# Small work and one low part from VectorE to GpSimd, a new order, and pair 2's rows centred ahead of the first mask

### What is the reference?

```python
x = x + tanh(g_xattn) * attention(layernorm(x), ctx, ctx)    # 16 heads of 16, causal, 64 tokens
h = layernorm(x)
combine = top-4 of softmax(h @ w_router), normalised         # 16 experts of 128
moe = sum_e combine_e * (silu(h @ w_gate[e]) * (h @ w_up[e])) @ w_down[e]
shared = (silu(h @ sh_gate) * (h @ sh_up)) @ sh_down         # 704 wide
x = x + tanh(g_ffn) * (moe + sigmoid(h @ sh_expert_gate) * shared)
```

### Which lines change?

For pairs 2 and 3 the product that ScalarE takes as bias when it centres (minus mean times root) moves from VectorE to GpSimd, in the first layernorm; in the second for pairs 0, 2 and 3 (pair 1 stays on VectorE). The low part of pair 0's turned rows is made on GpSimd (from `x2t` instead of PSUM), as those of pairs 2 and 3 were. GpSimd also makes the gate_up low part of chunk 4. All lists of `ORDER` are new; of these the part up to 30 us is shown, where pair 2 is centred first by ScalarE after pair 1's turned copies and TensorE turns its queries ahead of `project:0`. `WARM` is unchanged.

```diff
...
     "PE":
-        "value0:1 value1:1 project:0 queries:2 route:0 score:2 project:1 weigh:0 gate_up:0 route:1 gate_up:1 "
-        "gate_up:2 weigh:1 turn0:2 turn1:2 queries:3 value0:2 value1:2 gate_up:3 gate_up:4 down:0 score:3 "
+        "value0:1 value1:1 queries:2 project:0 score:2 route:0 project:1 gate_up:0 weigh:0 route:1 gate_up:1 "
+        "gate_up:2 weigh:1 turn0:2 turn1:2 value0:2 queries:3 value1:2 gate_up:3 gate_up:4 gate_up:5 score:3 "
...
     "Pool":
-        "root1:1 shift0:0 shift1:0 pack:0 shift0:1 shift1:1 pack:1 root2:0 root1:2 root1:3 root2:1 pack:2 "
-        "weights:0 weights:1 shift0:2 shift1:2 weights:2 weights:3 weights:4 weights:5 weights:6 root2:2 "
+        "pack:0 root1:1 shift0:0 shift1:0 shift0:1 pack:1 shift1:1 root1:2 center1:2 root2:0 center2:0 "
+        "root2:1 hidden_in:0 weights:0 root1:3 weights:1 center1:3 shift0:2 shift1:2 pack:2 weights:2 "
...
     "ACT":
-        "flatten:0 keys:0 query_copy:0 flatten:1 gates:0 keys:1 query_copy:1 exp0:0 weights:0 exp1:0 "
-        "turned0:0 weights:1 turned1:0 exp0:1 exp1:1 turned0:1 turned1:1 weights:2 center2:0 hidden_in:0 "
-        "center1:2 query_copy:2 center2:1 route_exp:0 hidden_in:1 weights:3 divide:0 weights:4 weigh:0 "
+        "flatten:0 keys:0 query_copy:0 flatten:1 keys:1 query_copy:1 weights:0 exp0:0 weights:1 gates:0 "
+        "exp1:0 turned0:0 turned1:0 exp0:1 exp1:1 turned0:1 turned1:1 center1:2 weights:2 center2:0 "
+        "query_copy:2 hidden_in:0 center2:1 weights:3 hidden_in:1 route_exp:0 weights:4 divide:0 center1:3 "
...
     "DVE":
-        "norm1:0 center1:0 keys:0 norm1:1 mask0:0 center1:1 mask1:0 mask0:1 mask1:1 scale0:0 norm1:2 scale1:0 "
-        "gates:0 residual:0 norm1:3 center2:0 scale0:1 scale1:1 center1:2 center1:3 residual:1 hidden_in:0 "
-        "weights:1 center2:1 choose:0 mask0:2 combine:0 hidden_in:1 mask1:2 weights:2 choose:1 weights:4 "
+        "norm1:0 center1:0 keys:0 norm1:1 center1:1 mask0:0 mask1:0 mask0:1 mask1:1 norm1:2 scale0:0 scale1:0 "
+        "residual:0 weights:1 scale0:1 scale1:1 gates:0 residual:1 norm1:3 center2:1 mask0:2 choose:0 "
+        "hidden_in:1 combine:0 mask1:2 weights:2 choose:1 weights:5 combine:1 gated:0 gated:1 gated:2 lo:0 "
...
-LO_ON_POOL = (0,3,6,9)
+LO_ON_POOL = (0, 3, 4, 6, 9)
 HIDDEN_LO_ON_POOL = ()
 
 MADE_KEYS = (0, 1)
 KEYS_ON_BOTH = (0,)
 CENTER_ON_ACT = (2, 3)
+
+ROWS_ON_DVE = (1,)
+SHIFT2_ON_DVE = (1,)
 
 
 WARM = {"start": 9, "keys": (0, 4), "queries": (2, 0), "score": (0, 1), "turn1": (0, 1), "value1": (0, 5),
@@ -365,9 +367,9 @@
             [sem(f"{n}{half}") for half in range(2)] for n in (
                 "scored", "masked", "maxed", "shifted", "probs_made", "probs_turned", "turned_copied",
                 "valued", "inv_made", "scaled"))
-        x2_made = sem("x2_made")
-        norm2_step, root2_made, shift2_made, x2_normed, x2_turned, x2t_made, x2t_lo_made = (sem(n) for n in (
-            "norm2_step", "root2_made", "shift2_made", "x2_normed", "x2_turned", "x2t_made", "x2t_lo_made"))
+        x2_made, shift2_pool = sem("x2_made"), sem("shift2_pool")
+        norm2_step, root2_made, shift2_made, x2_normed, x2_turned, x2t_made, x2t_lo_made, x2t_lo_pool = (sem(n) for n in (
+            "norm2_step", "root2_made", "shift2_made", "x2_normed", "x2_turned", "x2t_made", "x2t_lo_made", "x2t_lo_pool"))
         routed, logits_copied, top_made, route_step, exps_made, combine_step, combined = (
             sem(n) for n in ("routed", "logits_copied", "top_made", "route_step", "exps_made",
                              "combine_step", "combined"))
@@ -388,6 +390,12 @@
             if n < TAIL:
                 return [(GROUP_PAIRS - 1, slice(0, len(STEPS[n][1]) * GROUP))]
             return [(p, slice(p * PAIR, (p + 1) * PAIR)) for p in range(GROUP_PAIRS)]
+
+        def wait_rows(eng, p):
+
+            on_dve = sum(m in ROWS_ON_DVE for m in range(p + 1))
+            after(eng, x2t_lo_made, on_dve)
+            after(eng, x2t_lo_pool, p + 1 - on_dve)
 
         def wait_lo(eng, i):
 
@@ -566,6 +574,12 @@
                 nc.gpsimd.tensor_tensor(spread_[:, p:p + 1], spread_[:, p:p + 1], minus_half[:, :], ALU.pow)\
                     .then_inc(made, 1)
 
+            def minus_mean(out, moments_, spread_, made, p):
+
+                pool.wait_ge(root1_made if made is shift1_made else root2_made, p + 1)
+                nc.gpsimd.tensor_scalar(out[:, p:p + 1], moments_[:, p, 0:1], spread_[:, p:p + 1], -1.0,
+                                        ALU.mult, ALU.mult).then_inc(made, 1)
+
             def shift(p, half):
                 part = slice(8 * half, 8 * half + 8)
 
@@ -607,7 +621,7 @@
                 where = slice(p * PAIR, (p + 1) * PAIR)
                 nc.gpsimd.tensor_tensor(x2t_lo[:, :, where], x2t[:, :, :],
                                         x2t_hi[:, :, where].bitcast(f32), ALU.subtract)\
-                    .then_inc(x2t_lo_made, 1)
+                    .then_inc(x2t_lo_pool, 1)
 
             def add_shared():
 
@@ -623,15 +637,19 @@
                     pack(n)
                 if step == "root1":
                     root(rstd, root1_made, norm1_step, n)
+                if step == "center1" and n in CENTER_ON_ACT:
+                    minus_mean(shift1, moments, rstd, shift1_made, n)
                 if step == "root2":
                     root(rstd2, root2_made, norm2_step, n)
+                if step == "center2" and n not in SHIFT2_ON_DVE:
+                    minus_mean(shift2, moments2, rstd2, shift2_pool, n)
                 if step in ("shift0", "shift1"):
                     shift(n, int(step[-1]))
                 if step == "weigh":
                     weigh(n)
                 if step == "weights":
                     weights_lo(n)
-                if step == "hidden_in" and n >= GROUP_PAIRS:
+                if step == "hidden_in" and n not in ROWS_ON_DVE:
                     hidden_in(n)
                 if step == "lo" and n in HIDDEN_LO_ON_POOL:
                     hidden_lo(n)
@@ -676,7 +694,8 @@
 
             def center2(p):
 
-                sc.wait_ge(shift2_made, p + 1)
+                same = sum((m in SHIFT2_ON_DVE) == (p in SHIFT2_ON_DVE) for m in range(p + 1))
+                sc.wait_ge(shift2_made if p in SHIFT2_ON_DVE else shift2_pool, same)
                 after(sc, x2_turned, p)
                 nc.scalar.activation(x2_norm[:, :], resid[:, p, :], ACT.Identity,
                                      bias=shift2[:, p:p + 1], scale=rstd2[:, p:p + 1]).then_inc(x2_normed, 1)
@@ -699,6 +718,8 @@
 
                 sc.wait_ge(x2_turned, p + 1)
                 after(sc, routed, p)
+                if p > 0 and p - 1 not in ROWS_ON_DVE:
+                    sc.wait_ge(x2t_lo_pool, sum(m not in ROWS_ON_DVE for m in range(p)))
                 where = slice(p * PAIR, (p + 1) * PAIR)
                 nc.scalar.activation(x2t[:, :, :], banks(p)["x2"], ACT.Copy)
                 nc.scalar.activation(x2t_hi[:, :, where], banks(p)["x2"], ACT.Copy).then_inc(x2t_made, 1)
@@ -823,12 +844,6 @@
                 nc.vector.tensor_scalar(spread_[:, p:p + 1], moments_[:, p, 1:2], EPS, None, ALU.add)\
                     .then_inc(step, 1)
 
-            def shift(p):
-
-                ve.wait_ge(root1_made, p + 1)
-                nc.vector.tensor_scalar(shift1[:, p:p + 1], moments[:, p, 0:1], rstd[:, p:p + 1], -1.0,
-                                        ALU.mult, ALU.mult).then_inc(shift1_made, 1)
-
             def center1(p):
 
                 ve.wait_ge(root1_made, p + 1)
@@ -999,11 +1014,8 @@
                     norm(resid[:, n, :], stats, moments, rstd, norm1_step, n)
                 if step == "keys" and n in KEYS_ON_BOTH:
                     keys(n)
-                if step == "center1":
-                    if n in CENTER_ON_ACT:
-                        shift(n)
-                    else:
-                        center1(n)
+                if step == "center1" and n not in CENTER_ON_ACT:
+                    center1(n)
                 if step == "gates":
                     ve.wait_ge(tanh_made, 1)
                     nc.vector.tensor_scalar(half_tanh[:, :], gate_tanh[:, 1:2], 0.5, None, ALU.mult)\
@@ -1014,9 +1026,9 @@
                     scale(n, int(step[-1]))
                 if step == "residual":
                     residual(n)
-                if step == "center2":
+                if step == "center2" and n in SHIFT2_ON_DVE:
                     center2(n)
-                if step == "hidden_in" and n < GROUP_PAIRS:
+                if step == "hidden_in" and n in ROWS_ON_DVE:
                     hidden_in(n)
                 if step == "choose":
                     choose(n)
@@ -1087,7 +1099,7 @@
                 before = bank_user_before(p)
                 te.wait_ge(probs_made[half], p + 1)
                 if before is not None and half == 1:
-                    te.wait_ge(x2t_lo_made, before + 1)
+                    wait_rows(te, before)
```

(6 more changed lines are left out.)

### What does the profiler show before the change?

How to read it: one execution, slowest core, us unless ns; L and a number is a source line. 1 busy time by engine, 2 the same in 40 slices (tenths; PEclk the granted TensorE clock), 3 DMA queues, 4 the chain that set the end, 5 groups by cost and what they waited for, 6 DMA issues and landing times.

```text
span 135.2 us, 2694 instructions; the slowest of 8 cores (133.0 to 135.2 us)
## 1 busy us (share of the span) xinstructions
PE 126.0 (93%) x949; PEld 106.7 (79%) x949; DVE 97.5 (72%) x253; ACT 69.4 (51%) x152; POOL 66.7 (49%) x82
## 2 busy tenths in 40 slices
PE   6797988989899979999999999999999999999992
PEld 2243656789797959889888899889888999999991
DVE  2258798898996899869756928567989553474992
ACT  4156977687957595595118344356251442224420
POOL 4243754969866923392068202989973534220000
PEclk9999999999999999999999999999999999999999
DMA  3888897940145997200139999900030000000112
GB/s 48 206 271 280 151 275 193 246 154 7 15 164 190 293 290 270 111 7 5 51 117 147 124 185 343 255 24 0 5 124 32 0 2 0 5 0 0 38 42 78
DMA packets 7789, 16.05 MB, mean 119 GB/s; under 512 B 1152, under 2 KB 3424, under 8 KB 7776
## 3 DMA queue, kind: packets, MB, share of 16 engines
q1 hardware_dynamic: 7488, 15.34, 43.2%
q10 hardware_dynamic: 288, 0.54, 1.4%
HBM read 15.32 MB, written 0.56 MB: 117 GB/s over the span
## 4 chain that ended last, share of the span: by engine, by line
PE 79%; DVE 7%; ACT 4%; issue 4%; DMA 3%; POOL 1%; DVEq 0%; ACTq 0%; POOLq 0%
PE ffn_ps L1039 13%; PE ffn_ps L1041 13%; PE ffn_ps L1040 13%; PE att_ps L1039 9%; PE att_ps L1041 9%; PE att_ps L1040 9%; DMA v_raw<-in_values 3%; PE att_ps L1078 3%; DVE scores L856 3%; PE att_ps L1106 2%; PE att_ps L1127 1%; DVE row_max L860 1%; PE ffn_ps L1217 1%; PE att_ps L1056 1%; PE ffn_ps L1106 1%
## 5 line engine op out<-in xcount | busy, mean ns | idle before, releaser
L589 POOL TENSOR_TENSOR act<-act,spread 128x512 f32<-128x512 f32 (+1 forms) x20 | 23.2, 1172 | 33.5 <-DVE act L959 26.3
L1039 PE MATMUL ffn_ps<-x2t_hi,w_hi 128*128 128x256 f32 (+1 forms) x86 | 27.4, 319 | 0.1
L1041 PE MATMUL ffn_ps<-x2t_hi,wgu_lo 128*128 128x256 f32 (+1 forms) x86 | 26.9, 313 | 0.0
L1040 PE MATMUL ffn_ps<-x2t_lo,w_hi 128*128 128x256 f32 (+1 forms) x86 | 26.9, 313 | 0.0
L759 ACT ACTIVATE act<-ffn_ps 128x256 f32<-128x256 f32 (+2 forms) x24 | 10.8, 453 | 18.0 <-PE ffn_ps L1041 12.6
L735 ACT ACTIVATE w_hi<-raw 128x768 fp32r<-128x768 f32 x21 | 17.5, 840 | 4.4 <-PE att_ps L1041 4.4
L423 DVE TENSOR_TENSOR h_lo<-act,h_hi 128x512 fp32r<-128x512 f32 (+1 forms) x20 | 14.8, 763 | 5.4 <-ACT h_hi L770 5.4
L955 DVE SCALAR_TENSOR_TENSOR act<-act,ffn_ps 128x256 f32<-128x256 f32 (+2 forms) x24 | 12.1, 503 | 8.2 <-ACT act L759 8.2
L597 POOL TENSOR_TENSOR wd_lo<-raw,w_hi 128x256 fp32r<-128x256 f32 (+1 forms) x22 | 17.8, 831 | 0.2 <-ACT w_hi L735 0.2
L770 ACT ACTIVATE h_hi<-act 128x512 fp32r<-128x512 f32 (+2 forms) x22 | 10.9, 520 | 12.8 <-POOL act L589 12.5
L1039 PEld LDWEIGHTS ffn_ps<-x2t_hi,w_hi 128*128 128x128 f32 x86 | 16.2, 188 | 1.1 <-issue 0.2
(11 more groups left out here) (147 smaller groups left out, 271.7 us busy)
## 6 DMA issues: line engine op xcount, KB each, us to landing
raw<-in_weights SPq DMA_DIRECT2D x21, 384.0 KB, 8.9
spread<-combine_rows SPq DMA_DIRECT2D x7, 512.0 KB, 8.8
k_block<-in_keys SPq DMA_DIRECT2D x8, 128.0 KB, 5.2
v_raw<-in_values ACTq DMA_DIRECT2D x2, 264.0 KB, 5.4
v_raw<-in_values SPq DMA_DIRECT2D x2, 264.0 KB, 4.1
resid<-in_x SPq DMA_DIRECT2D x4, 128.0 KB, 6.7
spread<-combine_rows SPq DMA_DIRECT2D x2, 256.0 KB, 4.5
out<-resid SPq DMA_DIRECT2D x4, 128.0 KB, 1.7
```

What stands on the lines that cost most here:

```text
L589: nc.gpsimd.tensor_tensor(values, values, weight, ALU.mult).then_inc(weighted, 1)
L1039: nc.tensor.matmul(out_ap, a_hi, b_hi, start=first, stop=False, skip_group_check=True)
L1040: nc.tensor.matmul(out_ap, a_hi, b_lo, start=False, stop=False, skip_group_check=True)
L1041: return nc.tensor.matmul(out_ap, a_lo, b_hi, start=False, stop=last, skip_group_check=True)
```

### How fast was the old version?

| | |
|---|---|
| median of 3 runs | 137.11 us (135.91 to 137.67) |
| the profiled execution | 136.96 us, span 135.2 us |
| spans of the 8 cores | 133.0 to 135.2 us, core 1 the longest |
| TensorE busy | 126.0 us (93%), clock 1.0 |
| VectorE, ScalarE, GpSimd busy | 97.5, 69.4, 66.7 us |

### What was predicted before the run?

TensorE was taken to bound the kernel, so the change could only close gaps, nearly all before 60 us. First expert step 0.7 to 1.0 us earlier, later gaps nothing net: 137.1 minus 0.9 is 136.2 us, range 134.8 to 137.4.

### Did it help?

The kernel now needs 0.63% less time.

The changed kernel took 135.69 us (median of 20 runs), the kernel before 136.83 us in as many. The ratio is 0.9937 with a 95% interval of 0.9910 to 0.9964: 0.9 us faster (0.5 to 1.2). It leaves out slow runs, in which one or more cores had a lower clock (three of the changed kernel's 20), and isn't the quotient of the two medians, which differ by 1.14 us. The profiled execution took 135.58 us, its cores 132.0 to 133.9 us.

The account below looks back on a forecast made before the run.

Parts of the forecast that it names:

- First expert matmul 0.7 to 1.0 us earlier: TensorE's stretch from 20 to 29 us: the first expert matmul, at 28.86 before, was to come 0.7 to 1.0 us earlier.
- The wait of 0.73 us for pair 2's rows falls away: TensorE before pair 2's scores: centring pair 2 earlier was to take away its 0.73 us wait for the centred rows.
- Pair 1's residual 0.7 us earlier: VectorE, residual begun at 22.56: products and idle time ahead of it are 0.8 us, counted as 0.7 for the values floor.
- The transpose of the routing weights behind the first expert step takes away 0.30 us: TensorE before the first expert matmul: moving this transpose was to remove the 0.30 us wait for pair 0's routing weights.
- Later gaps net nothing: TensorE's later gaps are short; another order may close or open some tenths, counted as nothing net.
- From there to the end the gain is carried one for one: From 60 us on TensorE is busy all of the time, so the gain was to carry to the end one for one.
- The way to the other side: GpSimd answers later, row-maxima subtractions come late, TensorE waits about 1 us in attention of pairs 2 and 3: 138.0 us.

### Why was the prediction right?

The forecast was 136.2 us, 0.9 less than the 137.1 of the kernel before. The changed kernel measured 135.69 us, 0.9 us less by the ratio (0.5 to 1.2) and 1.14 by the two medians; the kernel before measured 136.83 in the same series, so 0.3 us of the distance to the forecast lie there. The main cause is the one that was named: pair 2's rows are centred, turned and scored while TensorE would wait for pairs 0 and 1, so the expert matmuls begin earlier. With pair 2 alone put back in its old place, TensorE's time from pair 1's values to the end of the span was 114.14 us, as before the change (114.09), where the changed kernel has 113.02. With the early start alone, on the old later lists and with two bias products of the second layernorm on VectorE, it was 113.19 us, and the kernel took 0.990 of before (0.985 to 0.996). The total came out close partly by luck, as two of its terms missed and nearly cancel.

- First expert matmul 0.7 to 1.0 us earlier: counted from the end of pair 1's values matmuls it was 1.50 us earlier (7.62 to 6.12). But 0.78 us of that is the transpose of pair 0's routing weights with its wait, which only moved behind the first expert step. The early start itself is worth 0.72 us (7.62 against 6.90 with the transpose put back ahead).
- The wait of 0.73 us for pair 2's rows falls away: it did. In its place pair 0's routing waits 0.40 us for low rows from GpSimd.
- Pair 1's residual 0.7 us earlier: relative to pair 1's values it came 0.57 us earlier (from 1.32 to 0.75 us behind them, cores 3 and 7). Pair 1's centred rows then lay ready 0.4 us before TensorE turned them, because TensorE was held up by pair 0's low rows. These, which the change moved to GpSimd, are what TensorE waits for now.
- The transpose of the routing weights behind the first expert step takes away 0.30 us: this step failed. With the transpose put back ahead, the start grew by 0.78 us and the stage behind it shrank by 0.77. The wait had moved, to 0.45 us for ScalarE's copy of the transpose's result.
- Later gaps net nothing: this failed too, between the first expert matmul and the first step over both groups. With the transpose put back ahead, the time behind the first expert matmul was 0.38 us shorter than before (106.09 against 106.47). TensorE's idle stretches of over 0.05 us there add up to 1.39 us before (core 7) and to 0.83 us in that run (core 4); the longest that the new order closed is 0.67 us, ahead of pair 2's routing transpose. With the transpose where the change has it, the transpose and its wait, about 0.8 us, outweigh this, and that time is 0.43 us longer than before.
- From there to the end the gain is carried one for one: this held. That part took 77.58 us before and 76.14 us after, and 1.43 us of it are two `down` steps that went ahead of it.
- In all, by the run with the transpose put back, 0.72 us come from the start and 0.38 from the time behind it: 1.1 on undisturbed cores, where the forecast had 0.9 made of 0.7 to 1.0 and nothing. With the old later lists 0.90 of the 1.07 us were there already, so by the stages the new later lists are worth about 0.2 us.
- The way to the other side, GpSimd answering later in the attention of pairs 2 and 3: it didn't come in the change, but it is real. With the old later lists behind the new start, pair 3's bias product took 1.05 us on GpSimd instead of 0.26, TensorE waited 0.68 us, and by the stages no gain was left (114.00 against 114.09).
- Not foreseen: single cores dropped to 1.2 GHz for a stretch, in some variants often. With the small products and pair 0's low rows back on VectorE the start was only 0.58 us longer, but the kernel took 1.015 of before (1.006 to 1.024), since 12 of 32 executions of a core then had a lower mean clock (1 of 56 for the kernel before in this series). Why these variants and not the kernel before, whose start is the longest of all, is open.

The gains overlap: putting pair 2 back costs 1.14 us of the start and putting the small work back 0.58, together more than the 1.07 us that the change gives in all, since both shorten the same chain up to pair 1's turning.

### What carries over to other kernels?

Follow a wait that a new order removes to the consumer behind it: an operation moved past a step brings its own reader's wait along, and only the sum of the stages on both sides tells whether anything was won. Before small work goes to GpSimd, look at what VectorE runs beside it on SBUF tiles at that moment. With eight cores, read the stages on every core: the slowest sets the time, and its lateness may be a load or a clock drop that the median core doesn't have. When two cores are compared, line them up by their work and not by the clock of the page: the same window holds other waits on a core that runs 0.5 us later.

### What did the runs show of the hardware?

- A one-column product on GpSimd took 1.05 us when it began 0.02 us behind the first of two VectorE subtractions of SBUF tiles, and was held over both; begun 0.11 us ahead of such a subtraction it took 0.26 us.
- Two variants lost the clock on single cores, not on all: it went to 0.50 of full speed (1.2 GHz). With pair 2 put back the time from pair 1's values to the first expert matmul was 8.8 us on such cores against 7.25; with the small work on VectorE the next stage, up to the first step over both groups, was 32.7 against 30.76. Core 0 of the kernel with the small work on VectorE, then core 1 of it (length of the stretch, busy us of PE, PEld, DVE, ACT, POOL, then the granted clock, DMA share, GB/s):

```profile
25.00:26.00 1.00, 1.00 (x9) 1.00 (x9) 0.93 (x8) 0.88 (x3) 1.00 (x2) 0.82 0.68 151
26.00:27.00 1.00, 1.00 (x7) 1.00 (x6) 0.93 (x4) 0.80 (x2) 0.47 (x1) 0.50 0.77 277
27.00:28.00 1.00, 1.00 (x7) 1.00 (x6) 1.00 (x2) 0.00 (x0) 0.18 (x1) 0.50 0.79 201
28.00:29.00 1.00, 0.60 (x3) 0.13 (x2) 0.28 (x1) 0.36 (x2) 1.00 (x1) 0.50 0.81 176
```

```profile
26.00:27.00 1.00, 1.00 (x10) 1.00 (x10) 0.90 (x6) 0.78 (x3) 0.88 (x1) 1.00 0.86 206
27.00:28.00 1.00, 0.75 (x7) 0.46 (x5) 0.96 (x2) 0.53 (x3) 0.00 (x0) 1.00 0.93 307
```

  The same program on two cores, 7 matmuls in a microsecond on the one and 10 on the other. In both kernels the drop came behind TensorE's waits ahead of the first expert matmul, but these don't decide it: other cores of the same execution had the same waits to 0.02 us and kept the full clock, and core 0 of the changed kernel kept it (mean 1.000) behind a wait of 1.59 us:

```profile
22.11 0.44 PE L1128 MATMUL att_ps<-ident,x_norm 128*128 128x128 f32 x2 [1.59 <-ACT x_norm L700]
```

  With the early start on the old later lists, core 7 dropped from 7.4 us on, long before that part, and its span was 134.5 us. What decides which core drops is not shown. The Trainium skill, "TensorE: Matmul & The Clock Gate", section "Part 1: The HAM clock gate", has the two levels, 1.2 and 2.4 GHz, and says that the slow one is the default and activity lifts it; the traces agree with the two levels, 0.50 and 1.00.
